# The first layer's last three gathers of a batch found by one-hot matmuls, and the message layer's sums kept in one PSUM bank

### What does this kernel compute?

```python
msgs = hn[src]                                        # first layer
sums = jax.ops.segment_sum(msgs, dst, num_segments=N_NODES)
hn_aggr = jnp.where(deg[:, None] > 0, sums / jnp.maximum(deg[:, None], 1.0), 0.0)
...
R = jax.nn.relu(abs_distances[:, None] @ w1 + b1) @ w2 + b2   # message layer
Y = spherical_harmonics(rel_vec)
Fj = features[src]
acc = acc + _NORM[i] * jnp.einsum('euv,ef,evi,ofi->euo', Rb[..., k], Yf, Fb, C)
out = out.at[dst].add(msg)
...
x = _layernorm(x + _L0_gnn_ref(x, src, dst), axis=-1)
x = _layernorm(x + _L1_gnn_ref(x, edge_weight, edge_attr_3, edge_index, ...), axis=-1)
```

### What was edited?

In the first layer only 13 of the 16 columns of a batch are gathered. For the other three, each source index is split into a row and a place: with nodes as 7 blocks of 14 nodes a partition, TensorE spreads the code "row + 128 x block" over partitions (two matmuls a column, with an identity), VectorE compares it with each of the codes "partition + 128 x block" into bf16 one-hots of 128 x 7 x 128 for each column, and TensorE multiplies these with x, held as three bf16 parts, into a bank of 14 nodes x 32 features (21 matmuls of 448 columns for each tile column). VectorE multiplies the bank with a one-hot of the place and sums the 14 nodes into the scan's input. The scan's inputs and outputs lose their extra carry column; the carry is added to the first column by an instruction of its own. In the message layer the eight halves are added into a PSUM bank with features outermost, two banks taking turns; the turned-back axes are added over the vector part of the same bank, and the scan reads the bank itself, so ScalarE's copies into the scan's input go.

```diff
+GT = 3
+DT = T - GT
+BL = 7
+LN = NPP // BL
...
-        terms = [sb(f"terms{k}", [P, D, T + 1]) for k in range(2)]
-        masks = [sb(f"masks{k}", [P, D, T + 1]) for k in range(2)]
-        runs = [sb(f"runs{k}", [P, D, T + 1]) for k in range(2)]
+        masks = [sb(f"masks{k}", [P, D, T]) for k in range(2)]
+        runs = [sb(f"runs{k}", [P, D, T]) for k in range(2)]
...
+        parts = [room[:, :].bitcast(BF16) for room in (rest_f, inv_len, w_sb)]
+        hot_s = [room[:, 0:GT * BL * P // 2].bitcast(BF16).rearrange("p (g a e) -> p g a e", g=GT, a=BL) for room in hid]
+        chosen = prod[0][:, :, :, :, :].rearrange("p a b c d -> p (a b c d)")[:, 0:GT * LN * D].rearrange(
+            "p (g l f) -> p g l f", g=GT, l=LN)
...
+        terms0 = [bank.rearrange("p (f t) -> p f t", t=T) for bank in (ps_r[:, 0, 1, :], ps_m[:, 0, :])]
+        terms2 = [ps_m[:, k, :].rearrange("p (f t) -> p f t", t=T) for k in range(2)]
+
+        rows = ps_r[:, 0, 2, 0:GT * P]
+        found = [bank[:, 0:LN * D] for bank in (ps_r[:, 1, 0, :], ps_r[:, 1, 2, :], ps_m[:, 1, :])]
 
...
-                        for t in range(T):
+                        for t in range(DT):
                             pool.indirect_dma_start(got_deep[k][:, t, :], None, x,
...
-                act.copy(terms0[k][:, :, 1:T + 1], got_deep[slot].rearrange("p t f -> p f t")
+                act.copy(terms0[k][:, :, 0:DT], got_deep[slot][:, 0:DT, :].rearrange("p t f -> p f t")
...
-            def scalars_and_masks(b, k):
-                act.wait_ge(summed, b + 1)
+            def masks2(b, k):
                 if not isinstance(b, int) or b > 1:
                     act.wait_ge(scanned, BATCHES + b - 1)
-                act.copy(terms[k][:, 0:MUL, 1:T + 1],
-                         ps_m[:, 0, :].rearrange("p (t o) -> p o t", o=D)[:, 0:MUL, :]).then_inc(m0_copied, 1)
...
-            def vectors(b, k):
-                act.wait_ge(axes_summed, b + 1)
-                act.copy(terms[k][:, MUL:D, 1:T + 1].rearrange("p (u i) t -> p t i u", i=3),
-                         ps_m[:, 1, 0:T * 3 * MUL].rearrange("p (t i u) -> p t i u", i=3, u=MUL)
-                         ).then_inc(rotated_out, 1)
-
...
-                act.copy(terms[1 - k][:, :, 0:1], runs[k][:, :, T:T + 1]).then_inc(carried, 1)
...
+            def spread_codes(b):
+
+                if not isinstance(b, int) or b > 0:
+                    pe.wait_ge(hot_s_ready, b)
+                for g in range(GT):
+                    one = bass.ds(b * GT + g, 1)
+                    pe.matmul(rows[:, g * P:(g + 1) * P], code_a[:, one].to_broadcast([P, P]), ident_b[:, :],
+                              start=True, stop=False)
+                    mm = pe.matmul(rows[:, g * P:(g + 1) * P], code_r[:, one].to_broadcast([P, P]), ident_b[:, :],
+                                   start=False, stop=True)
+                mm.then_inc(rows_ready, 1)
+
+            def find(b, k):
+
+                pe.wait_ge(hot_s_ready, b + 1)
+                for g in range(GT):
+                    if not isinstance(b, int) or b > 0:
+                        pe.wait_ge(selected, GT * (b - 1) + g + 1)
+                    for a in range(BL):
+                        for n, part in enumerate(parts):
+                            mm = pe.matmul(found[g], hot_s[k][:, g, a, :], part[:, a * LN * D:(a + 1) * LN * D],
+                                           start=(a == 0 and n == 0), stop=(a == BL - 1 and n == 2))
+                    mm.then_inc(found_ready, 1)
+
+            def layer0(i, first, last):
                 for k in range(2):
-                    pe.wait_ge(hot_ready, 2 * i + k + 1)
-                    for t in range(T):
-                        mm = pe.matmul(counts, hot_p[k][:, t, :], hot_j[k][:, t, :],
-                                       start=(first and k == 0 and t == 0), stop=(last and k == 1 and t == T - 1),
-                                       skip_group_check=True)
-                    mm.then_inc(hot_counted, 1)
-
-            count(0, True, False)
+                    b = 2 * i + k
+                    spread_codes(b + 1)
+                    find(b, k)
+                    count(b, k, first and k == 0, last and k == 1)
+
+            pe.wait_ge(codes_ready, 4)
+            spread_codes(0)
+            pe.wait_ge(parts_ready, 3)
+            layer0(0, True, False)
             with pe.Fori(1, PAIRS - 1) as i:
-                count(i, False, False)
-            count(PAIRS - 1, False, True)
+                layer0(i, False, False)
+            layer0(PAIRS - 1, False, True)
 
...
                 if vs[0] == 0:
                     pe.wait_ge(halves_ready, GROUPS * (b + 1))
-                    if not isinstance(b, int) or b > 0:
-                        pe.wait_ge(back_ready, b)
-                        pe.wait_ge(m0_copied, b)
+                    if not isinstance(b, int) or b > 1:
+                        pe.wait_ge(scanned, BATCHES + b - 1)
                 for v in vs:
-                    mm = pe.matmul(ps_m[:, 0, :], ident[:, :], halves[k][:, v, :, :].rearrange("p t o -> p (t o)"),
+                    mm = pe.matmul(terms2[k].rearrange("p o t -> p t o"), ident[:, :], halves[k][:, v, :, :],
                                    start=(v == 0), stop=(v == MUL - 1))
                 if vs[-1] == MUL - 1:
                     mm.then_inc(summed, 1)
 
-            def add_axes(b):
+            def add_axes(b, k):
                 pe.wait_ge(back_ready, b + 1)
-                if not isinstance(b, int) or b > 0:
-                    pe.wait_ge(rotated_out, b)
                 for a in range(3):
-                    mm = pe.matmul(ps_m[:, 1, 0:T * 3 * MUL], ident[:, :],
-                                   back[:, a].rearrange("p t i u -> p (t i u)"), start=(a == 0), stop=(a == 2))
+                    mm = pe.matmul(terms2[k][:, MUL:D, :].rearrange("p (u i) t -> p t i u", i=3), ident[:, :],
+                                   back[:, a], start=(a == 0), stop=(a == 2))
                 mm.then_inc(axes_summed, 1)
...
                     radial(b, k, 1)
-                    if not isinstance(b, int) or b > 1:
-                        add_axes(b - 2)
                     if not isinstance(b, int) or b > 0:
                         add_halves(b - 1, 1 - k, (0, 1, 2))
+                    if not isinstance(b, int) or b > 1:
+                        add_axes(b - 2, k)
...
+            def split_x():
+
+                x_flat = x_sb[:, :, :].rearrange("p j f -> p (j f)")
+                left = span_room
+                hi, mid, lo = parts
+                dve.wait_ge(loaded_x, 48)
+                dve.wait_ge(w_copied, (COLS + P - 1) // P)
+                dve.tensor_copy(hi, x_flat).then_inc(parts_ready, 1)
+                dve.wait_ge(parts_ready, 1)
+                s.mark(dve.tensor_tensor(left, x_flat, hi, ALU.subtract))
+                s.settle()
+                dve.tensor_copy(mid, left).then_inc(parts_ready, 1)
+                dve.wait_ge(parts_ready, 2)
+                dve.tensor_tensor(lo, left, mid, ALU.subtract).then_inc(parts_ready, 1)
+
+            def make_hot_s(b, k):
+
+                if not isinstance(b, int) or b > 1:
+                    dve.wait_ge(found_ready, GT * (b - 1))
+                dve.wait_ge(rows_ready, b + 1)
+                dve.tensor_tensor(hot_s[k].rearrange("p g a e -> p a g e"),
+                                  spread(rows.rearrange("p (g e) -> p g e", g=GT), 1, BL),
+                                  block_row[:, :].unsqueeze(2).unsqueeze(3).to_broadcast([P, BL, GT, P]),
+                                  ALU.is_equal).then_inc(hot_s_ready, 1)
+
+            def select(b, k):
+
+                for g in range(GT):
+                    dve.wait_ge(found_ready, GT * b + g + 1)
+                    dve.tensor_tensor(chosen[:, g], found[g].rearrange("p (l f) -> p l f", f=D),
+                                      spread(hot_l[:, g, :], 2, D), ALU.mult).then_inc(selected, 1)
+                dve.wait_ge(selected, GT * (b + 1))
+                dve.wait_ge(terms1_ready, b + 1)
+                s.mark(dve.tensor_reduce(terms0[k][:, :, DT:T].rearrange("p f g -> p g f"),
+                                         chosen.rearrange("p g l f -> p g f l"), AX.X, ALU.add))
+                s.settle()
+
...
             def scan(b, k):
 
-                s.mark(dve.tensor_copy(terms0[k][:, :, 0:1], runs[1 - k][:, :, T:T + 1]))
-                s.settle()
+                carry(b, k, terms0[k])
                 scan_terms(k, terms0[k])
+
+            def carry(b, k, added):
+                s.mark(dve.scalar_tensor_tensor(added[:, :, 0], runs[1 - k][:, :, T - 1], same[:, bass.ds(b * T, 1)],
+                                                added[:, :, 0], ALU.mult, ALU.add))
+                s.settle()
 
...
                     make_hot(b, k).then_inc(hot_ready, 1)
+                    s.mark(dve.tensor_tensor(hot_l[:, :, :], spread(iota[:, 0:LN], 1, GT),
```

(106 more changed lines are left out.)

12 lines of the change are left out of this document (3 added, 9 removed).

### What did one profiled run look like?

One profiled execution on the slowest core, in us unless ns is written; L12 is line 12 of the kernel. 1 busy time (PEld: TensorE's weight loads), 2 busy tenths in 40 slices (PEclk: granted clock), 3 DMA queues, 4 the chain that ended last, 5 costly groups with the idle time before them and its releaser, 6 DMA issues. The chain is left out here.

```text
span 5401.4 us, 36322 instructions
## 1 busy us (share of the span) xinstructions
PE 2295.8 (43%) x10405; PEld 1638.4 (30%) x10405; DVE 2684.3 (50%) x3111; ACT 821.9 (15%) x1332; POOL 3473.8 (64%) x3343
## 2 busy tenths in 40 slices
PE   0000000000000000012587776778887787878732
PEld 0000000000000000012455554555555465556522
DVE  6112212222122221244587677777776687778733
ACT  1000101111011110110122122222221222222210
POOL 6775666656666566642677665666766766777642
PEclk9999999999999999999899898989988898989965
DMA  3101101111011110110122121122211221212200
GB/s 80 21 18 27 25 18 31 25 30 25 18 31 25 30 23 17 31 28 18 39 48 49 38 45 43 44 44 45 52 44 38 45 51 44 46 45 51 45 19 14
DMA packets 179134, 190.03 MB, mean 35 GB/s; under 512 B 62610, under 2 KB 146213, under 8 KB 172583
## 3 DMA queue, kind: packets, MB, share of 16 engines
q1 hardware_dynamic: 72486, 134.98, 8.9%
q0 software_dynamic: 106624, 54.80, 6.9%
HBM read 126.92 MB, written 62.61 MB: 35 GB/s over the span
## 5 line engine op out<-in xcount | busy, mean ns | idle before, releaser
L523 POOL DMA_INDIRECT got<-x_d,idx x1568 | 1769.9, 1129 | 884.1 <-issue 511.8
L754 PE MATMUL ps_r<-wc,hid 128*128 128x256 f32 x3136 | 1011.6, 406 | 448.2 <-ACT hid L627 219.2
L696 PE MATMUL ps_r<-hot_j,hot_p 128*128 128x98 bf16 x1568 | 145.9, 282 | 2157.0 <-issue 1201.6
L842 DVE TENSOR_TENSOR hot_p<-ps_r,dst_p 128x2048 bf16<-128x2048 f32 x98 | 223.6, 2282 | 1664.4 <-remote 1196.1
L1236 DVE TENSOR_TENSOR prod<-ps_r,f_along 128x1024 f32<-128x1024 f32 x392 | 479.0, 1222 | 660.3 <-remote 439.6
L696 PEld LDWEIGHTS ps_r<-hot_j,hot_p 128*128 128x128 bf16 x1568 | 125.0, 141 | 2178.0 <-issue 1238.6
L483 POOL DMA_INDIRECT got<-in_x_dram,idx_deep x448 | 443.8, 991 | 425.1 <-ACT ps_m L558 197.0
L754 PEld LDWEIGHTS ps_r<-wc,hid 128*128 128x128 f32 x3136 | 521.7, 203 | 633.5 <-issue 463.3
L756 PEld LDWEIGHTS ps_r<-wc,hid 128*128 128x128 f32 x3136 | 631.0, 201 | 122.9 <-issue 27.5
L756 PE MATMUL ps_r<-wc,hid 128*128 128x128 f32 x3136 | 633.4, 285 | 25.3 <-issue 25.1
L483 POOL DMA_INDIRECT f_along<-in_x_dram,idx_deep x448 | 426.7, 952 | 137.7 <-issue 137.7
(11 more groups left out here) (149 smaller groups left out, 2361.3 us busy)
## 6 DMA issues: line engine op xcount, KB each, us to landing
run_d<-runs_t SPq DMA_DIRECT2D x196, 256.0 KB
hid<-weight_t SPq DMA_DIRECT2D x98, 512.0 KB
got<-x_d,idx POOLq DMA_INDIRECT x1568
got<-in_x_dram,idx_deep POOLq DMA_INDIRECT x448
f_along<-in_x_dram,idx_deep POOLq DMA_INDIRECT x448
f_across<-in_x_dram,idx_deep POOLq DMA_INDIRECT x448
frame_d<-x_sb SPq DMA_DIRECT2D x7, 1008.0 KB
frame<-frame_d SPq DMA_DIRECT2D x98, 72.0 KB
```

What stands on the lines that cost most here:

```text
L523: pool.indirect_dma_start(got[k][:, t, :], None, x1_d, bass.IndirectOffsetOnAxis(ap=idx[k][:, t:t + 1], axis=0)).then_inc(got2_landed[k], 16)
L696: mm = pe.matmul(counts, hot_p[k][:, t, :], hot_j[k][:, t, :], start=(first and k == 0 and t == 0), stop=(last and k == 1 and t == T - 1), ...
L754: pe.matmul(ps_r[:, g % 2, t // 2, 256 * (t % 2):256 * (t % 2) + 256], h, wc[:, 0:256], start=True, stop=True)
L842: s.mark(dve.tensor_tensor(hot_p[k][:, :, :], spread(iota, 1, T), spread(dst_p[:, cut], 2, P), ALU.is_equal))
```

### How long did it take before?

| | before |
|---|---|
| median time | 5389.31 us |
| the profiled execution: its own time, its span | 5403.2 us, 5401.4 us |
| TensorE matmul busy | 2295.8 us (43%) |
| VectorE busy | 2684.3 us (50%) |
| ScalarE busy | 821.9 us (15%) |
| GpSimd busy | 3473.8 us (64%) |
| busy from 350 to 2060 us (first layer): TensorE, VectorE, GpSimd | 105.71, 418.61, 1108.49 us of 1710 |
| busy from 2450 to 5150 us (message layer): TensorE, VectorE, GpSimd | 2063.70, 1947.97, 1786.84 us of 2700 |

### Did it help?

Run time went up by 8.9%.

| | before | after |
|---|---|---|
| median time, ten runs each on one chip | 5380.19 us | 5857.83 us |
| ratio after to before, 95% interval | | 1.0892 [1.0857, 1.0927] |
| the profiled execution: its own time, its span | 5403.2 us, 5401.4 us | 5892.0 us, 5890.0 us |
| TensorE matmul busy | 2295.8 us (43%) | 3790.6 us (64%) |
| VectorE busy | 2684.3 us (50%) | 3435.5 us (58%) |

A forecast was written before the change was run, and what follows sets the result against it. It took GpSimd's gathers and its waits for VectorE to bound the first layer, and 20 us a batch after the change. Sum: 5389 - 302 + 21 - 20 = 5088 us; predicted 5090 us, range 4820 to 5580.

The forecast's parts named there:

- The gathers: First layer, GpSimd: three fewer gathers a batch at 1.26 us each take away 370 us over 98 batches.
- The price of the matmuls: First layer, TensorE: 63 new matmuls of 448 columns cost 5 to 27 us a batch, taken as 15.
- VectorE's work: First layer: new one-hots 3.0 us, products 1.5, sum 1.5, present elements 4.6; about 11 us a batch.
- I reckon 9 us here, so 20 us a batch: First layer: VectorE's waits for TensorE, 6.7 us a batch in the message layer, taken as 9; a batch takes 20 us.
- The term of -302 us: First layer: at 20 us a batch it takes 1960 us instead of 2262.
- a release that the trace can't name: First layer before the change: VectorE stands up to 39.37 us ahead of a one-hot, on an unnamed release.
- The way to the other side: First layer: matmuls at 27 us and more a batch, TensorE sets 2650 us, kernel near 5780 us; chance of slower 0.34.
- The start: Before the first layer: the first split of x and of the sources adds about 21 us.
- The message layer: Message layer: shedding small ScalarE copies, mostly off the path, saves 20 us.

The follow-up runs named there:

- the message layer's whole part: The kernel after, but gathering all 16 first-layer columns again without the one-hot search, the new carry kept in both layers: 1.0433 times the kernel before.
- the first layer's part alone: The kernel after, but with the message layer's old sums, copies and order, the new carry kept: 1.1026 times the kernel before.

### Why was the prediction wrong?

The main cause: while GpSimd issues indirect gathers without a break, TensorE's matmuls and its signals are held up, and the change put 63 more matmuls of every batch, on which VectorE waits, behind such a stream. With it the first layer came out 193 us longer and the start 52 us. In the message layer the new carry instruction made the same signals later: that layer grew by 226 us, nearly as much. The numbers that show the hold-up: with one gather a batch the new first layer took 13.65 us a batch, with all 13 gathers in one stream 25.44, and with the same 13 gathers and a 2.2 us pause after every fourth 21.90, so that the kernel came to 1.0170 times the time before instead of 1.0892. In the message layer VectorE stood 5.6 us a batch before and 7.8 us after ahead of products whose last matmul had already started, and not at all with one gather a batch.

- **The gathers.** Three fewer at 1.26 us a batch were to save 370 us of GpSimd's time. They did: 294 fewer gathers, and one still took 0.94 to 0.98 us and 0.30 us of issue. But GpSimd wasn't what set the new pace. It now stands 20.6 us of every 52.4 us cycle of two batches and waits for VectorE's and TensorE's side to free a slot.
- **The price of the matmuls.** The prediction bounded the 63 matmuls by 5 to 27 us a batch and took 15. At full pace a batch took TensorE 13.0 us. The Trainium skill, page "TensorE: Matmul & The Clock Gate", section "Wait — 56ns, not 53.3ns?", gives columns / 2.4 GHz and 2.5 ns at the high level and columns / 1.2 GHz at the low one; an estimate from that page for 448 columns is 0.189 and 0.373 us, and the trace agrees with 0.19 and 0.37. This step held for TensorE left alone.
- **VectorE's work.** 11 us a batch were expected, and its operations sum to 13.0: 2.95 for the new one-hots, 2.27 and 1.78 for those of the destinations, 0.19 for the place, 3 x 0.62 for the products, 2.47 for the sum, 1.22 and 0.27 for scan and carry. The term was 2 us too small, half of it in the sum over the 14 nodes, put at 1.5. That didn't decide: with one gather a batch VectorE's work set a pace of 13.65 us.
- **The step that failed: "I reckon 9 us here, so 20 us a batch".** The 9 us of waits were scaled up from the message layer as if they were a property of a dense TensorE. They were 12.5 us ahead of the new one-hots and products alone, and a batch took 25.44 us, because the waits come from GpSimd's stream. Of a cycle of 52.4 us some 27 us pass with matmuls 0.7 to 2.8 us apart, and the other 25 us are about what two batches take at 13 us. The term of -302 us became +193. A hint was to be had from the trace before: VectorE stood 39.37 us for a count of 16 small matmuls, and the prediction noted the wait, called it a release that the trace can't name, and gave it no term in the sum. It was TensorE's signal, 39.4 us late under the stream and 0.30 us without one.
- **The way to the other side.** It named TensorE at 27 us a batch and 5780 us, near the 5858 us measured, but for another reason: the matmuls were not dear, they were held up, and nearly half of the loss is in the message layer. The nearness is luck.
- **The start.** 21 us were expected for splitting x and the sources, 86 measured. Without an unbroken stream, with one gather or with the pauses, the start grew by 34 us; the other 52 us go with the first stream, and are put down to the first batches' matmuls behind it.
- **The message layer.** It was to shed 20 us with ScalarE's copies; it grew by 226 us. With nothing changed in the kernel before but the carry (the instruction, narrower tiles, one small ScalarE copy less), the time was 1.0435 times that before [1.0362, 1.0508], as with the message layer's whole part (1.0433). So no cost of the sums in PSUM and the dropped copies shows; beside the search, going back to the old ones made the kernel slower still, 1.1026 [1.0978, 1.1073]. The prediction gave the carry no term at all. On VectorE it takes 0.27 us; what it did besides is that the scan behind it no longer lengthens the gather that it meets (0.98 us before, 0.01 after), so GpSimd streams differently and TensorE's signals come later. A sum of two SBUF tiles put ahead of the carry lengthened the gathers by 1.01 us again, took the late signals from 7.8 to 5.7 us a batch and, though it is added work, brought the kernel from 1.0892 to 1.0777. That the lost interruption is the way by which the carry costs is thus supported, and not shown in full.

### What carries over to other kernels?

A wait of VectorE on TensorE that is far longer than TensorE's work while a third engine streams, and short while that engine is idle (39.4 and 0.30 us here), is no slack: before work is moved onto TensorE, look at what the third engine did during the wait. Where GpSimd streams indirect gathers beside matmuls on which others wait, try pauses in the stream; here a wait of 2.2 us after every fourth gather gave back 343 us of the first layer. And a small instruction can cost far more than its own time, if it changes when another engine's work starts: 0.27 us of carry a batch came with 2.3 us. Read again after a change what each stream meets.

### What did the runs show of the hardware?

- A stream of indirect gathers on GpSimd holds TensorE up: matmuls 0.7 to 2.8 us apart instead of 0.19, from 9 us after the stream's start to 4 us after its end, on a grid of 0.70 us, and completion signals 39.4 us late instead of 0.30. A pause of 2.2 us after every fourth gather took VectorE's wait ahead of the new one-hots from 805.1 to 0.0 us. The Trainium skill, page "SBUF — State Buffer", section "Who interferes with whom", says of the memory's ports that "PE and ACT never wait on anyone." What was measured here is a wait of TensorE all the same; by what path it comes about, no run here shows. The instructions on GpSimd, the transfers behind them and the profiler's own records of TensorE's instructions are candidates that no run told apart.
- One scan of 544 columns over two SBUF tiles made a gather on GpSimd 0.98 us longer, and a sum of two SBUF tiles 1.01 us. The same section says that a VectorE instruction with two inputs in SBUF contends with a GpSimd instruction that reads SBUF, and with these two the trace agrees. The order of starting decides: beside VectorE's sums of two SBUF tiles, 225 of 235 gathers that began in the sum's first microsecond were longer, and 2 of 220 that were already under way. A scan over two SBUF tiles that follows a 0.3 us carry found 82 gathers under way for 0.28 us, and they took 0.945 us, no longer than others.
- The two parts don't add: the first layer's part alone cost 10.3%, the message layer's 4.3%, both together 8.9%. Both contain the carry.
